# The order of the early loads in a fused attention and spiking-FFN kernel: value weights later, bands in two parts, output weights in eight pieces

### What does this kernel compute?

```python
def layer(x):                       # x: (8, 2048, 1024), one sequence a core
    x = x + attn(layernorm(x))
    return x + ffn(layernorm(x))

def attn(x):                        # 16 heads of 64, window of 128 back
    g = x @ Wg.T + bg               # "genes"
    v = x @ Wv.T + bv
    corr = (cosine(g_i, g_j) * mask + 1) / 2
    denom = mean_j(corr) + 0.5
    fit = 1 / (denom * sum_i(1 / denom))
    a = softmax(where(mask, corr * fit[i], -1e10))
    return (a @ v) @ Wo.T + bo

def ffn(x):                         # FF = 4096
    y = square(relu(x @ W_fc.T)) @ W_proj.T
    return spikes(y, steps=5) / 5   # a count of thresholds passed
```

### What was edited?

The sync queue loads only the first 256 columns of the bands after the third x tile, on a semaphore of their own (`s_bd`); the rest of the bands and three small constants are loaded at step 6. The value weights wait until x tiles 0 to 3 and those 256 columns have landed. The output weights are loaded in eight pieces, at steps 4 to 11, in place of one at step 5. On TensorE the first half of tile 0's genes stands ahead of the second turn. On VectorE `shift(2)` moves behind the statistics of tile 3, and `bvrep` moves to step 11.

```diff
+    s_bd = sem("bd")
...
-    CST = [(band_sb, band), (onesb_sb, onesb), (bvp_sb, bvp), (w64_sb, w64)]
-    N_CST = 16 * len(CST)
+    CST = [(onesb_sb, onesb), (bvp_sb, bvp), (w64_sb, w64)]
+    N_CST = 16 * (1 + len(CST))
...
         sp.dma_start(out=xa[0][:], in_=xin[256:384, :]).then_inc(s_x[0], 16)
-        for dst, src in CST:
-            sp.dma_start(out=dst[:], in_=src[:]).then_inc(s_cst, 16)
+        sp.dma_start(out=band_sb[:, 0:256], in_=band[:, 0:256]).then_inc(s_bd, 16)
...
+            if t == 6:
+                sp.dma_start(out=band_sb[:, 256:1024], in_=band[:, 256:1024]).then_inc(s_cst, 16)
+                for dst, src in CST:
+                    sp.dma_start(out=dst[:], in_=src[:]).then_inc(s_cst, 16)
...
         gp.wait_ge(s_wg[1], 16)
+        gp.wait_ge(s_bd, 16)
+        gp.wait_ge(s_x[0], 32)
+        gp.wait_ge(s_x[1], 32)
         for nh in range(2):
             load_cols(wv_sb, wvT, nh, s_wv[nh])
...
-            if t == 5:
-                gp.dma_start(out=wo_sb[:].rearrange("p (c d) -> p c d", c=NC),
-                             in_=woT[:].rearrange("(c p) d -> p c d", p=128)).then_inc(s_wo, 16)
+            if 4 <= t < 12:
+                c = t - 4
+                gp.dma_start(out=wo_sb[:, 1024 * c:1024 * c + 1024],
+                             in_=woT[128 * c:128 * c + 128, :]).then_inc(s_wo, 16)
...
-                te.wait_ge(s_wo, 16)
+                te.wait_ge(s_wo, 16 * NC)
...
+        genes(0, 0)
         turn_x(1)
-        genes(0, 0)
         genes(1, 0)
...
+            if t == 1:
+                shift(2)
...
             if t == 0:
-                ve.wait_ge(s_cst, N_CST)
+                ve.wait_ge(s_bd, 16)
                 ve.tensor_scalar(bandm[:], band_sb[:, 0:256], 1.0 / (2 * T), None, ALU.mult
                                  ).then_inc(s_bs, 1)
                 stats(2)
-                shift(2)
+            if t == NT - 5:
+                ve.wait_ge(s_cst, N_CST)
                 ve.tensor_copy(bvrep[:].rearrange("p (c q) -> p c q", c=NC),
```

### What did one profiled run look like?

How to read it: one execution, slowest core, us unless ns; L and a number is a source line. 1 busy time by engine, 2 the same in 40 slices (tenths; PEclk the granted TensorE clock), 3 DMA queues, 4 the chain that set the end, 5 groups by cost and what they waited for, 6 DMA issues and landing times.

```text
span 776.2 us, 12753 instructions; the slowest of 8 cores (770.4 to 776.2 us)
## 1 busy us (share of the span) xinstructions
PE 720.7 (93%) x4292; PEld 342.6 (44%) x4292; DVE 469.5 (60%) x734; ACT 276.5 (36%) x464; POOL 43.0 (6%) x37
## 2 busy tenths in 40 slices
PE   3589989998989999989999999999999999999995
PEld 1234434444555555444444444444444444444442
DVE  1389879867888888543346654166633265643457
ACT  3257656537787878233200033100233000332000
POOL 1011312220000000000000000000000000000000
PEclk9879999999999999999999999999999999999998
DMA  9897996367688959999411110111200022100021
GB/s 155 152 176 129 168 213 130 57 95 167 130 208 200 177 199 194 236 203 190 141 41 68 68 42 0 55 55 69 95 1 1 1 69 95 55 0 1 15 95 54
DMA packets 62656, 81.45 MB, mean 105 GB/s; under 512 B 36609, under 2 KB 40833, under 8 KB 61570
## 3 DMA queue, kind: packets, MB, share of 16 engines
q1 hardware_dynamic: 52082, 57.58, 26.2%
q0 software_dynamic: 10512, 23.07, 21.1%
HBM read 75.39 MB, written 19.92 MB: 123 GB/s over the span
## 4 chain that ended last, share of the span: by engine, by line
PE 73%; DVE 8%; DMA 6%; issue 5%; ACT 4%; SPq 2%; DVEq 0%; POOL 0%; ACTq 0%; POOLq 0%
PE ps L657 28%; PE ps L681 27%; PE ps L503 5%; PE ps L519 4%; ACT e L1057 3%; PE ps L705 3%; DMA wg_sb<-wgT 3%; DMA x2d<-x 2%; PE psT L477 1%; DVE cnt L945 1%; PE ps L625 1%; DMA w_sb<-w 1%; SPq L340 1%; DVE pvT L896 1%; DVE x L883 1%
## 5 line engine op out<-in xcount | busy, mean ns | idle before, releaser
L1063 ACT ACTIVATE frb<-ps 128x512 f32<-128x512 f32 x128 | 76.4, 597 | 314.0 <-PE ps L657 298.4
L868 DVE TENSOR_TENSOR hA<-frb 128x512 bf16<-128x512 f32 x96 | 64.8, 691 | 79.5 <-ACT frb L1063 79.5
L945 DVE SCALAR_TENSOR_TENSOR cnt<-ps,cnt 128x512 bf16<-128x512 f32 x128 | 88.6, 692 | 15.8 <-DVE cnt L940 5.4
L681 PE MATMUL ps<-wpB,hA 128*128 128x512 bf16 x384 | 85.7, 379 | 0.0
L940 DVE TENSOR_SCALAR cnt<-ps 128x512 bf16<-128x512 f32 x32 | 22.0, 688 | 93.8 <-PE ps L681 93.8
L519 PE MATMUL ps<-wg_sb,xnT 128*128 128x512 bf16 x256 | 64.1, 408 | 8.2 <-ACT xnT L985 7.1
L657 PE MATMUL ps<-xT2a,wfcA 128*128 128x512 bf16 x256 | 66.6, 383 | 0.0
L657 PE MATMUL ps<-xT2a,wfcB 128*128 128x512 bf16 x256 | 66.2, 381 | 0.0
L657 PE MATMUL ps<-xT2b,wfcB 128*128 128x512 bf16 x256 | 65.7, 379 | 0.0
L657 PE MATMUL ps<-xT2b,wfcA 128*128 128x512 bf16 x256 | 65.7, 379 | 0.0
L1057 ACT ACTIVATE e<-ps 128x1024 bf16<-128x1024 f32 (+1 forms) x64 | 60.2, 994 | 6.2 <-PE ps L607 6.1
(11 more groups left out here) (97 smaller groups left out, 933.0 us busy)
## 6 DMA issues: line engine op xcount, KB each, us to landing
xa<-xin SPq DMA_DIRECT2D x16, 512.0 KB, 5.0
xr<-xin SPq DMA_DIRECT2D x16, 512.0 KB, 6.6
x2d<-x SPq DMA_DIRECT2D x16, 512.0 KB, 8.8
x2r<-x2d SPq DMA_DIRECT2D x16, 512.0 KB, 3.6
out<-ob SPq DMA_DIRECT2D x32, 256.0 KB, 2.0
wfcA<-wfcT POOLq DMA_DIRECT2D x4, 1024.0 KB, 12.0
wfcB<-wfcT POOLq DMA_DIRECT2D x4, 1024.0 KB, 12.1
xtd<-xt SPq DMA_DIRECT2D x12, 256.0 KB, 9.2
```

Source lines behind the costliest of these rows:

```text
L681: mm = te.matmul(bank(y0 + nh), hid(f)[:, 128 * tti:128 * tti + 128], wproj(f, nh), start=(f == 0), stop=(f == NF - 1))
L868: ve.tensor_tensor(hid(f), frb[F % 3][:], frb[F % 3][:], ALU.mult).then_inc(s_h, 1)
L945: op = ve.scalar_tensor_tensor(cnt[(n + k) % 2][:], y, TH[k], cnt[(n + k - 1) % 2][:], ALU.is_gt, ALU.add)
L1063: sc.activation(frb[F % 3][:], bank(FB[F % 4]), AF.Relu).then_inc(s_r, 1)
```

### How long did it take before?

| what | value |
|---|---|
| time, median of 3 runs | 779.75 us (777.68 to 899.55) |
| profiled execution, its own time | 777.56 us |
| span of its slowest core (core 2) | 776.2 us |
| spans of the eight cores | 770.4 to 776.2 us |
| busy TensorE / VectorE / ScalarE | 93% / 60% / 36% of the span |
| granted TensorE clock, 30 to 43 us | 0.64 |
| granted TensorE clock, 119 to 128 us | 0.81 |

### Did it help?

Run time went down by 0.93%.

The changed kernel took 771.55 us (770.87 to 771.92, four runs). Against the kernel before, the ratio is 0.9907, with a 95% interval of 0.9881 to 0.9933: 0.93% faster, about 7.2 us. The profiled execution took 770.87 us, and its slowest core, core 6, spans 769.4 us, 6.8 less than core 2 did.

A forecast was written before the change was run, and what follows sets the result against it. The prediction took TensorE as busy in the first stage, about 170 us, with gains only from idle gaps on the chain of waits: 3 + 4.7 + 0.5, about 8 us, less 0.5, giving 772 us, range 766 to 778.

The forecast's parts named there:

- The first gap: First stage, 30 to 43 us: VectorE's wait for w_sb, bvrep and the scale leave the chain, about 3.6, counted 3 us.
- the cap: Fifth tile of x, 2.12 us wait at 47.27: asked for about 2 us earlier, competes with value weights; 3 us counted.
- The second gap: First stage, output weights' single 24.1 us transfer: eight smaller ones take away VectorE's idle time until 106.76, 4.7 us.
- the clock: TensorE up to 128 us, 16 products in 5.30 us, not 3.62: a third of 1.7 us counted, 0.5 in the sum.
- a late first half: First half of the value weights in the first stage arrives late: 0.5 us taken off the gain.
- The split of the bands: First gap: with the needed quarter of the bands asked for first, bandm runs at about 31.8, without the 2.22 us wait.
- The product ahead of the turn: First product ahead of the second turn: gives nothing, since the wait for the weights' second half, to 22.5 us, stays.
- The first term: First gap's share of the sum: 3 us, before 0.5 off for a late first half of the value weights.
- The feared other side: First stage: value weights land some 8 us late, pieces slow every load of x by a few us; ends at 782 us.

### Why was the prediction right in its sum and wrong in its parts?

The main cause of the gain of 0.93% (about 7.2 us) is the loading of the output weights in eight pieces in place of one transfer. Alone in the kernel before the pieces brought 0.72% (ratio 0.9911 to 0.9945, about 5.6 us); with everything else changed and the one transfer put back, 0.16% was left (0.9973 to 0.9996, about 1.2 us).

**The first gap: the step that failed.** The prediction said that the first genes wait for constants and for work in front of them on VectorE, and counted 3 us for taking that away, less 0.5 for value weights that come late. All of the change but the eight pieces measured about 1.2 us (0.3 to 2.1) where 2.5 were counted. `bandm`, the scaled bands that wait for the last constant, did move by 3.0 us (33.7 to 30.7 us in the median of the cores). The prediction named the cap, the fifth tile of x, which is asked for only about 2 us earlier, and then counted more than the cap allows. The traces show the cap at work: the tile was asked for 2.3 us earlier in the median (37.8 to 35.5), VectorE's wait for it grew from 1.7 to 3.8 us, and its statistics start 1.1 us earlier (45.8 to 44.7). The genes of that tile start 1.9 us earlier (57.5 to 55.6), and those of tile 9 as well. That is more than 1.1 because on five of the eight cores of the kernel before TensorE ran without a pause from tile 2's genes to tile 4's, and so was itself the last to be ready.

**The second gap: right in mechanism, and in size partly by luck.** The prediction said that a single transfer of 24.1 us holds up two transposes on the sync queue (8.34 and 7.25 us), so that a tile of x comes late and VectorE idles 4.72 us; it counted 4.7 us, and 0.5 for the clock. With the transfer put back alone the long transposes (6.15 and 8.62 us) and the wait (3.0 to 5.2 us on all eight cores) came back; with the pieces alone they went. From the genes of tile 9 to those of tile 12 the slowest core fell from 27.77 to 22.55 us, just the 5.2 that were counted. On a middle core it was 26.4 to 22.55, only 3.9. The slowest core did not have the longest wait (that was 4.94 us, on core 5), but the longest such stretch. The parts within differ: the two steps to tile 11 gave 4.2 us and not 4.7, and the step from there to tile 12 gave 1.05 and not 0.5. Step 10, which has no value product, still makes TensorE wait 0.56 us and then 0.47, but the clock no longer falls: the products of tile 11 take 3.61 us and not 5.30, and the granted clock from 119 to 128 us rose from 0.81 to 1.00.

**The value weights: the cost was looked for in the wrong place.** The prediction took off 0.5 us for a late first half. It landed at 28.73 + 12.0 = 40.7 us on core 6 and was used at 44.55: no wait. The cost falls on the fifth tile of x, which travels beside them: with the second half held back until that tile had landed, the wait for it fell to 0 to 2.3 us. And with the value weights asked for early again, `bandm` started no later (30.3 us) and the time, 0.9926 of before, can't be told from that of the changed kernel. That they come later brought nothing that was measured; whether it costs a little, as an earlier start of tile 9 by 1.1 us in that run suggests, stays open.

**The split of the bands** was given credit for the end of the wait of `bandm`. With all the constants in front again and only the value weights late, `bandm` started at 30.2 us, so either part is enough by itself. In that run three cores waited about 2 us for the sixth tile, and it took 0.9950 of the time before.

**The product ahead of the turn** was said to give nothing, because the second half of the gene weights lands only at 22.5 us. That step is wrong: TensorE was what ended the chain there. In the kernel before three products run behind the turn without a pause, from 19.04 to 26.6 us, so the landing at 22.5 stopped none of them:

```profile
19.04 7.56 PE L519 MATMUL ps<-wg_sb,xnT 128*128 128x512 bf16 x24
```

With one of them ahead of the turn, only two are left. The order put back alone started `bandm` 0.9 us later and the constant row (the value bias times the output weights, late in the first stage) 0.5 us later.

So the total agrees with the forecast partly by luck. The first term, 2.5 us with its deduction, lies outside the 0.3 to 2.1 that were measured for it. The second, 5.2 us, can't be told from its measured 5.6.

**The feared other side** was that value weights land 8 us after TensorE wants them and that the pieces slow the loads of x. The changed kernel shows neither. Part of it was seen when the second half of the value weights was asked for some 14 us later, at 43.04 us: TensorE waited 2.0 to 5.8 us for it, and the gain shrank to 0.16%, with no gain at all within the interval.

On how transfers of different queues meet, the Trainium skill says, in "DMA: Bandwidth & Descriptors", section "Issuing engines are not separate DMA queues", that DMAs started by the scalar, sync or gpsimd engine run on the same 16 DMA engines and interleave. This case agrees: beside a GpSimd load of 24.1 us, and a bias load of the sync queue, sync-queue transposes took 8.34 and 7.25 us where they take 1.2 in quiet stretches.

Two things were not tested: whether smaller pieces in a row would do as well as pieces spread over eight steps, and how much of the long transposes is owed to the 512 KB bias load, which all these kernels ask for just ahead of them. It took 15.0 us to land in the kernel before, and 9.4 after.

### What carries over to other kernels?

Where a queue issues loads and other work in one order, one long transfer from another queue can make that queue late, here by two transposes of 8.34 and 7.25 us; cut it into pieces and spread them, one a step, and check in the trace that the issue times of that queue are even again. Before counting what a removed wait gives, follow the chain to the next thing that arrives on its own clock (here the fifth tile of x) and let that cap the sum. When two parts of a change both remove a wait, its price is counted once: taking back either one alone left it removed.

### What did the runs show of the hardware?

Holding back 1 MB of a 2 MB load shortened the wait for a tile of x of 512 KB from a median of 3.8 us to between 0 and 2.3; the tile that took 8.95 us beside the value weights is one of a kind of load whose median is 5.2.

The length of a transpose on the sync queue follows what else is in flight: 1.2 us in quiet stretches, and 1.23 just behind the request for a 256 KB piece of the output weights; 5.11 us beside a piece and the 512 KB bias load; 8.34 and 8.62 beside the one transfer of 2 MB and the bias load. That column of the timeline shows the contention (from 85.19 us in the kernel before) earlier than the idle time of VectorE does (the 4.72 us until 106.76).
